# Stack rows laid out by token halves, and row maxima moved by GpSimd

## The edit

The scratch tensors `part_scr` and `pos_scr` and the stacks in SBUF get an axis for the half of the tokens, so that the row of one stack half (16 heads by 256 tokens, bfloat16) is 8 KB without a gap in DRAM and in SBUF; the stores of the parts now write pieces of 256 tokens. The inputs `x`, `ctx_t` and `masks` are laid out on the host so that each partition's share of a group is one run. The stores and loads of the row maxima are issued by GpSimd between its own operations, and no longer by SyncE. The operations on the engines work on the same elements through views with one more axis (left out below where only the view changes).

```diff
 def build(nc, x, ctx_t, masks, pos, slopes, w_attn, w_exp_t, w_con, up_bias, out_bias,
           up_factors, down_factors, up_mix, down_mix, ones, out):
-    part_scr = nc.dram_tensor("part_scr", (2, 2, PARTS, DM, GT), BF16).ap()
-    pos_scr = nc.dram_tensor("pos_scr", (2, PARTS, P, GT), BF16).ap()
+    part_scr = nc.dram_tensor("part_scr", (2, 2, 2, PARTS, DM, GT // 2), BF16).ap()
+    pos_scr = nc.dram_tensor("pos_scr", (2, 2, PARTS, P, GT // 2), BF16).ap()
...
-        stack_ = ((HEADS, GT), BF16)
+        stack_ = ((2, HEADS, GT // 2), BF16)
         (q_stack_0, k_stack_0, values_0, w2h, w2l, gh, gl) = region(
             "attend_mem", [stack_, stack_, ((GB, HEADS, VW), F32)],
...
                 def load_x(g, n_round):
-                    sp.dma_start(x_all[:, bass.ds(GB * g, GB), :],
-                                 x[bass.ds(GB * g, GB)].rearrange("b p n -> p b n")).then_inc(x_in[n_round], 16)
+                    sp.dma_start(x_all.rearrange("p b n -> p (b n)")[:, bass.ds(GB * DM * g, GB * DM)],
+                                 x[bass.ds(g, 1)].rearrange("g p n -> p (g n)")).then_inc(x_in[n_round], 16)
 
                 def load_ctx(g):
-                    sp.dma_start(ctx_raw[:], ctx_t[bass.ds(g, 1)].rearrange("g p k n -> p (g k) n"))\
+                    sp.dma_start(ctx_raw.rearrange("p k n -> p (k n)"), ctx_t[bass.ds(g, 1)].rearrange("g p n -> p (g n)"))\
                         .then_inc(ctx_in, 16)
 
...
-                        sp.dma_start(part_scr[g.start % 2, side, :, m * P:(m + 1) * P, :].rearrange("a p n -> p a n"),
-                                     parts[:, n]).then_inc(parts_stored[side], 16)
-
-                def store_max(g, b):
-
-
-                    wait_apart(sp, turn_free, turn_at("rows", g, b) + 1)
-                    sp.dma_start(max_scr[b], max_rows[:, b, :]).then_inc(max_stored[b], 16)
-
-                def load_max(g, b):
-
-                    wait_apart(sp, max_stored[b], 16 * (g.n + 1))
-                    sp.dma_start(q_stack[g.start % 2][SCORE_ROWS:SCORE_ROWS_M, :, b * P:(b + 1) * P],
-                                 max_scr[b].rearrange("(a h) n -> a h n", a=PARTS)).then_inc(max_in[b], 16)
+                        sp.dma_start(part_scr[g.start % 2, side, :, :, m * P:(m + 1) * P, :].rearrange("f a p n -> p (f a) n"),
+                                     parts[:, n].rearrange("p f a n -> p (f a) n")).then_inc(parts_stored[side], 16)
...
                     for side, st, pieces in ((0, q_stack[r], [(0, 0, 3), (3, 0, 2), (5, 0, 1)]),
                                              (1, k_stack[r], [(0, 0, 3), (3, 1, 2), (5, 2, 1)])):
-                        scr = part_scr[r, side].rearrange("a (i h) n -> (a i) h n", h=HEADS)
+                        scr = part_scr[r, side, half].rearrange("a (i h) n -> (a i) (h n)", h=HEADS)
+                        to = st[:, half].rearrange("p h n -> p (h n)")
                         for row, part, n in pieces:
-                            sp.dma_start(st[HD * row:HD * (row + n), :, tok], scr[HD * part:HD * (part + n), :, tok])\
+                            sp.dma_start(to[HD * row:HD * (row + n)], scr[HD * part:HD * (part + n)])\
                                 .then_inc(stack_in[r][half], 16)
                         row = 6 * HD + (PARTS if side == 0 else 0)
-                        sp.dma_start(st[row:row + PARTS, :, tok], pos_scr[side][:, bass.ds(HEADS * g.n, HEADS), tok])\
+                        pos_rows = pos_scr[side, half].rearrange("a h n -> a (h n)")
+                        sp.dma_start(to[row:row + PARTS],
+                                     pos_rows[:, bass.ds(HEADS * (GT // 2) * g.n, HEADS * (GT // 2))])\
                             .then_inc(stack_in[r][half], 16)
...
                 def step(butterfly, maxima, attend, project, value):
-                    def with_max(store=None, load=None):
-
-                        if maxima and store is not None:
-                            store_max(maxima, store)
-                        if maxima and load is not None:
-                            load_max(maxima, load)
-
-                    if attend:
-                        store_max(attend, GB - 1)
                     if project and project.start + 1 < G:
                         load_x(project.n + 1, (project.start + 1) % 2)
-                    if attend:
-                        load_max(attend, GB - 1)
                     if value and value.start == G - 1:
...
-                    with_max(store=0)
                     if value:
                         load_stacks(value, attend, 0)
-                    with_max(load=0)
-                    with_max(store=1)
                     if value:
                         load_stacks(value, attend, 1)
-                    with_max(load=1)
-                    with_max(store=2)
                     g = project
                     if g:
                         wait_apart(sp, mask_ready, g.n)
-                        sp.dma_start(mask_raw[:].rearrange("p s b n -> p (s b) n"),
-                                     masks[bass.ds(g.n, 1)].rearrange("g p s b n -> p (g s b) n"))\
+                        sp.dma_start(mask_raw.rearrange("p s b n -> p (s b n)"),
+                                     masks[bass.ds(g.n, 1)].rearrange("g p s n -> p (g s n)"))\
                             .then_inc(mask_in, 16)
-                    with_max(load=2)
...
                         for side in range(2):
-                            sp.dma_start(pos_scr[side].rearrange("a p n -> p a n"), posp[:, side]).then_inc(pos_stored, 16)
+                            sp.dma_start(pos_scr[side].rearrange("f a p n -> p (f a) n"),
+                                         posp[:, side].rearrange("p f a n -> p (f a) n")).then_inc(pos_stored, 16)
...
                         wait_apart(pool, part2_done, 4 * g.n + n + 1)
-                        nc.gpsimd.tensor_tensor(part(n, 2), rest[:, n % 2], part(n, 1), ALU.subtract)\
+                        nc.gpsimd.tensor_tensor(part(n, 2), halves(rest[:, n % 2]), part(n, 1), ALU.subtract)\
...
+                def store_max(g, b):
+
+
+                    wait_apart(pool, turn_free, turn_at("rows", g, b) + 1)
+                    pool.dma_start(max_scr[b], max_rows[:, b, :]).then_inc(max_stored[b], 16)
+
+                def load_max(g, b):
+
+                    wait_apart(pool, max_stored[b], 16 * (g.n + 1))
+                    pool.dma_start(q_stack[g.start % 2][SCORE_ROWS:SCORE_ROWS_M, b // 2, :, b % 2 * P:(b % 2 + 1) * P],
+                                 max_scr[b].rearrange("(a h) n -> a h n", a=PARTS)).then_inc(max_in[b], 16)
+
                 def step(butterfly, maxima, attend, project, value):
+                    if attend:
+                        store_max(attend, GB - 1)
+                    if attend and not maxima:
+                        load_max(attend, GB - 1)
                     if project and not maxima:
                         norm_rstd(pool, project.n)
                     for b in range(GB):
                         if maxima:
                             split_max(maxima, b)
+                        if maxima and attend and b == 0:
+                            load_max(attend, GB - 1)
+                        if maxima and b >= 2:
+                            load_max(maxima, b - 2)
+                        if maxima and 1 <= b:
+                            store_max(maxima, b - 1)
+                        if maxima and b == GB - 1:
+                            load_max(maxima, 2)
                         if value and b == 0:
...
-                            last = nc.tensor.matmul(dst[:, j * P:(j + 1) * P], keep[0:rows, h, tok],
-                                                    move[0:rows, h, tok], start=(not with_masks and j == 0), stop=(j == 3),
+                            last = nc.tensor.matmul(dst[:, j * P:(j + 1) * P], keep[0:rows, f, h, tok],
+                                                    move[0:rows, f, h, tok], start=(not with_masks and j == 0), stop=(j == 3),
...
-        "x": arr(x),
-        "ctx_t": arr(ctx_1024).reshape(G, GT, KD, P).transpose(0, 3, 2, 1),
-        "masks": np.stack([mask.transpose(0, 2, 1, 3), mask.transpose(0, 3, 1, 2)], 2),
+        "x": arr(x).reshape(G, GB, P, DM).transpose(0, 2, 1, 3).reshape(G, P, GB * DM),
+        "ctx_t": arr(ctx_1024).reshape(G, GT, KD, P).transpose(0, 3, 2, 1).reshape(G, P, KD * GT),
+        "masks": np.stack([mask.transpose(0, 2, 1, 3), mask.transpose(0, 3, 1, 2)], 2).reshape(G, P, 2, GB * P),
```

More of the change, by code:

```diff
@@ L151, in build @@
             "project_mem",
-            [((GB, DM), F32), tokens, tokens, ((2, GT), F32), ((KD, GT), F32), ((4, PARTS, GT), BF16), *[weight] * 4],
+            [((GB, DM), F32), tokens, tokens, ((2, GT), F32), ((KD, GT), F32), ((4, 2, PARTS, GT // 2), BF16), *[weight] * 4],
             [((HC, DM + 1), F32), ((HC, DM), F32), ((FACTOR_N,), F32), ((HC, DM + 1), F32), *[((HC, P), F32)] * 2])
@@ L166, in build @@
```

(50 more changed lines are left out.)

## What the kernel has to compute

```python
def _L0_xattn_ref(query, keys, values, W_q, W_k, W_v, W_o, query_pos, key_pos, mask):
    Q = (query @ W_q.T).reshape(b, q_len, 16, 16).transpose(0, 2, 1, 3)   # K, V alike
    scores = jnp.einsum('bhqd,bhkd->bhqk', Q, K) * scale
    scores = scores - slopes[None, :, None, None] * (query_pos[:, :, None] - key_pos[:, None, :])[:, None]
    scores = jnp.where(mask[:, None, :, :] == 0, -jnp.inf, scores)
    m = jnp.max(scores, axis=-1, keepdims=True)
    e = jnp.exp(scores - m)
    attn = e / (1.0 + jnp.sum(e, axis=-1, keepdims=True))
    out = jnp.einsum('bhqk,bhkd->bhqd', attn, V)
    return out.transpose(0, 2, 1, 3).reshape(b, q_len, 256) @ W_o.T

def _L0_ffn_ref(x, ...):
    h = butterfly(x @ W_exp + b_exp, up_weights, 1024)
    h = butterfly(gelu(h + up_bias), down_weights, 1024)
    return h @ W_con + b_con + down_bias

x = x + _L0_xattn_ref(_layernorm(x), ctx_1024, ctx_1024, ...)
x = x + _L0_ffn_ref(_layernorm(x), ...)
```

## The kernel as it stood

| | |
|---|---|
| time, median of 3 runs | 606.98 us (606.91 to 610.38) |
| profiled execution, its own time | 604.59 us |
| its span in the trace | 602.7 us |
| TensorE busy | 478.1 us (79%) |
| VectorE busy | 337.8 us (56%) |
| ScalarE busy | 292.1 us (48%) |
| GpSimd busy | 148.1 us (25%) |
| DMA | 84,377 packets, 65.84 MB, 80,099 packets under 2 KB |

### Profiler output for the unedited kernel

The page is one execution under the profiler, slowest core; times in us unless marked ns, Lnnn a source line. Parts: engine busy times, 40 slices in busy tenths (PEclk is TensorE's granted clock), DMA queues, the critical chain, the costliest instruction groups (busy, mean ns, idle before and its releaser), DMA issues. The chain is left out here.

```text
span 602.7 us, 11763 instructions
## 1 busy us (share of the span) xinstructions
PE 478.1 (79%) x4202; PEld 401.5 (67%) x4202; DVE 337.8 (56%) x687; ACT 292.1 (48%) x534; POOL 148.1 (25%) x314
## 2 busy tenths in 40 slices
PE   1755837887969869598646885879999999999996
PEld 1533625765857758477534654658999989999996
DVE  5873735666738647486348487453455355454442
ACT  2540324454536546365346574654455455555442
POOL 4331622324325233243211031002022021120210
PEclk9965878988978979889776987999999999999999
DMA  8879897796987969949679600000000001000001
GB/s 311 243 152 165 234 152 169 155 152 205 142 126 215 159 178 163 145 157 165 134 264 158 133 5 4 3 1 1 1 35 35 0 35 36 0 35 35 0 35 36
DMA packets 84377, 65.84 MB, mean 109 GB/s; under 512 B 7139, under 2 KB 80099, under 8 KB 84195
## 3 DMA queue, kind: packets, MB, share of 16 engines
q1 hardware_dynamic: 84340, 65.36, 53.2%
HBM read 47.39 MB, written 17.96 MB: 108 GB/s over the span
## 5 line engine op out<-in xcount | busy, mean ns | idle before, releaser
L824 DVE TENSOR_REDUCE neg_max<-psum 128x4 f32<-128x512 f32 x128 | 82.3, 684 | 85.8 <-PE psum L1013 85.6
L684 ACT ACTIVATE exps<-psum 128x512 f32<-128x512 f32 x128 | 68.9, 591 | 65.3 <-PE psum L1013 65.2
L1324 PEld LDWEIGHTS psum<-attend_mem,attend_mem 128*128 128x128 f32 x768 | 98.0, 191 | 3.3
L1324 PE MATMUL psum<-attend_mem,attend_mem 128*128 128x256 f32 x768 | 100.2, 283 | 0.0
L1312 PE MATMUL psum<-project_mem,value_mem 128*128 128x512 f32 x384 | 96.3, 392 | 1.4 <-PEq L467 1.4
L1278 DVE TENSOR_TENSOR attend_mem<-odd_stack_mem,attend_mem 128x512 fp32r<-128x512 f32 x64 | 49.7, 777 | 81.9 <-ACT attend_mem L1264 81.8
L1263 ACT ACTIVATE odd_stack_mem<-psum,hid_bias 128x512 f32<-128x512 f32 x64 | 44.1, 690 | 86.7 <-PE psum L1312 85.2
L1312 PEld LDWEIGHTS psum<-project_mem,value_mem 128*128 128x128 f32 x384 | 69.0, 189 | 13.8 <-issue 1.6
L1013 PE MATMUL psum<-attend_mem,attend_mem 102*128 102x128 bf16 (+1 forms) x512 | 50.0, 246 | 34.8 <-DMA attend_mem<-max_scr 29.6
L1013 PE MATMUL psum<-odd_stack_mem,odd_stack_mem 102*128 102x128 bf16 (+1 forms) x512 | 47.6, 241 | 31.4 <-DMA odd_stack_mem<-max_scr 19.6
L1013 PEld LDWEIGHTS psum<-attend_mem,attend_mem 102*128 102x128 bf16 (+1 forms) x512 | 38.2, 112 | 46.7 <-issue 33.3
(11 more groups left out here) (104 smaller groups left out, 776.9 us busy)
## 6 DMA issues: line engine op xcount, KB each, us to landing
part_scr<-project_mem SPq DMA_DIRECT2D x32, 384.0 KB, 3.6
attend_mem<-part_scr SPq DMA_DIRECT2D x16, 384.0 KB
odd_stack_mem<-part_scr SPq DMA_DIRECT2D x16, 384.0 KB
x_all<-in_x SPq DMA_DIRECT2D x8, 512.0 KB, 5.6
project_mem<-in_ctx_t SPq DMA_DIRECT2D x8, 512.0 KB, 4.7
value_mem<-in_masks SPq DMA_DIRECT2D x8, 512.0 KB, 6.7
attend_mem<-part_scr SPq DMA_DIRECT2D x16, 256.0 KB
odd_stack_mem<-part_scr SPq DMA_DIRECT2D x16, 256.0 KB
```

The costliest lines, as they stand in the source:

```text
L684: nc.scalar.activation(exps[i % 2][:, 4 * q:4 * q + 4, :].rearrange("p h n -> p (h n)"), SLOT[0][:, q, :], ACT.Exp).then_inc(bank_free[0][ ...
L824: nc.vector.tensor_reduce(neg_max[:, b, h:h + 4], SLOT[slot][:, q, :].rearrange("p (h n) -> p h n", n=P), AX_X, ALU.max, negate=True).then ...
L1324: last = nc.tensor.matmul(Y[b // 2][:, (b % 2) * DM:(b % 2 + 1) * DM], t[:, c % HID_BUFS, tok], w[:, c, :], start=(c == 0 and i == 0 and b ...
```

## Timing with the edit

Change in run time: +1.4%.

The changed kernel takes 613.42 us (median of 16 runs, 610.65 to 616.01), the kernel before 605.24 us in as many runs: ratio 1.0144, 95% interval 1.0117 to 1.017. It is slower by 1.4%. The profiled execution has a span of 611.1 us.

The account below looks back on a forecast made before the run. The prediction took the DMA engines as the limit from 40 to 345 us, with TensorE waiting. Per step 6.5 us of waits plus 2 us slow matmuls, less 2, over about 6.5 steps: 606.98 - 42 = 565 us, range 543 to 593.

Parts of the forecast that it names:

- The new layout relieves the transfers: In the attention, 40 to 345 us: 8 KB instead of 512-byte pieces bring the stack loads' transfer time well below the step.
- The waits for the maxima go, 6.5 us a step, and 2 us of slow matmuls behind them: In each attention step, TensorE's 6.5 us of waits go, plus about 2 us, by estimate, of slow score matmuls.
- The forecast's sum over the span, 62.5 us: TensorE's waits for the row maxima, 29.6 + 19.6 + 7.4 + 5.9 us; removing all would give about 545 us.
- GpSimd's order gives back 2 us a step: In each attention step, loads waiting for stores on GpSimd hold back the next split and third parts: 2 us taken back.
- A queue of its own would free the maxima: In the attention, the row maxima leave SyncE's queue, where they stood behind stack-load issues of 3.6 to 4.8 us.
- The two parts of the change, one gain: Layout and move to GpSimd priced together: 6.5 us in each of about 6.5 attention steps, 42 us.
- The other side: Slower case: GpSimd issues cost several us each, ordered waits delay maxima and third parts 10 us a step; 617 us; slower: 0.09.

## Looking back

### Why the prediction was wrong

The main cause of the measured outcome: GpSimd works in order, and the change put loads that wait for a store to land ahead of the split of the context, GpSimd's subtraction that makes the low part of the context, which TensorE needs for the keys. Beside the stack loads that wait is up to 9 us. GpSimd stood 59.7 + 49.4 = 109.1 us for these stores, and TensorE 44.4 us for the split behind them. With three of a step's eight issues put behind the split, and nothing else changed, TensorE's wait for the split was gone and the kernel took 582.18 us instead of 613.42. With every issue left where the change put it on GpSimd, but loads that wait for no store, it took 551.55 us; there the maxima's trip is off TensorE's path too.

- *The new layout relieves the transfers.* Right. The DMA engines' share from 160 to 200 us fell from 0.92 to 0.64 (to 0.76 with the layout alone, whose steps are shorter), three issues of a stack load hold SyncE for 1.2 us instead of 3.6 to 4.8, and the layout alone made the kernel 4.1% faster, 580.03 us. What of this gain comes from the faster transfers and what from the freed queue was not separated.
- *The waits for the maxima go, 6.5 us a step, and 2 us of slow matmuls behind them.* The waits mostly went: those of the matmuls for the maxima fell from 49.2 us to 17.6. The forecast's sum over the span, 62.5 us, had added the waits of the weight loads, which overlap those of the matmuls. But the time did not follow, since TensorE now waits for the split of the context instead; and its granted clock from 120 to 280 us is 0.84 where it was 0.90, so nothing shows the 2 us. With the layout alone a step fell by 3.4 us, from 38.8 to 35.4; the forecast had 8.5 for the layout and the move together.
- *GpSimd's order gives back 2 us a step.* This is the step of the forecast that failed. With the new layout in both, a step takes 43.1 us when GpSimd issues the maxima and 35.4 us when SyncE does: the move costs 7.7 us a step, and 33.4 us in all (613.42 against 580.03). The forecast named the danger, that a load waiting for its store holds back what stands behind it, but priced it at 2 us, from no row of such a wait and beside GpSimd's busy time, 13.53 us of 40. Its free time was of no use, since its instructions stand in line behind the wait. Two things were not put together. First, how long the store takes to land: the trace of the kernel before had it, a median of 5.9 us to landing, and SyncE itself waiting up to 6.4 us between a store and its load:

```profile
max_scr<-max_rows SPq DMA_DIRECT2D x32, 12.0 KB, 5.9
```
```profile
SPq L495 <- DMA max_scr<-max_rows: 31.1, 10, 6.4
```

  The distance from a store to its load on SyncE was read as time behind the stack loads' issues alone; in ten places SyncE waited for the landing, 31.1 us in all, and that wait moved with the loads to GpSimd. Second, what stands behind the wait: the forecast named the next split of the maxima and the third parts, and left out the low part of the context, the one that TensorE stands waiting for.
- *A queue of its own would free the maxima.* This was implied, and the store did not land much sooner for it. In the changed kernel the store from GpSimd still takes a median of 5.1 us to land, against 5.9 from SyncE:

```profile
max_scr<-max_rows POOLq DMA_DIRECT2D x32, 12.0 KB, 5.1
```

  With the loads of the stack rows cut to 512 bytes each, the median landing of the same store, from the same queue, was 2.2 us, GpSimd's waits of 7.76 and 4.31 us in a step fell to none and 1.90 us, and the kernel took 560.93 us in one run. So the store is slowed by what the DMA engines carry, not by whose queue it stands in. The Trainium skill says so in "DMA: Bandwidth & Descriptors", section "Issuing engines are not separate DMA queues": transfers issued by different engines end up on the same 16 DMA engines and interleave, and issuing from several only saves the issuer's time. The two medians agree with it.
- *The two parts of the change, one gain.* The forecast did not price the layout and the move apart. Alone, the layout gains 25.7 us (605.73 to 580.03) and the move to GpSimd loses 18.7 (605.73 to 624.47); together they lose 8.2. Added to the move, the layout gains only 11 us (624.47 to 613.42), while TensorE's wait for the context is shortened from 56.2 to 44.4 us in all. Nor did the move gain anything in the one other order that was tried: 582.18 us with three of the issues put later, 580.03 with the layout alone.
- *The other side.* The forecast did describe a loss, at 617 us, by issues that cost GpSimd several us each and waits in order that delay its work by 10 us a step, and gave it a chance of 0.09. The waits in order were the mechanism; the issues were not (0.54 and 0.71 us each), and what TensorE stood waiting for was the split of the context, not the maxima and the third parts. That 617 lies near 613.42 is in part luck: it sets a gain of 8.5 us a step against 10 lost over 6.5 steps, where the layout gained 3.4 and the move lost 7.7. And there are fewer such steps than that: four lost 15.3 us, and the start and the end of the attention gave 6.8 back. The chance was far too low for a wait that stood in the trace.

Left open: with the three issues put later the kernel took 582.18 us where 573 were expected, and GpSimd still stood 71.2 us for stores. Which of its later work this delays was not tried.

### What to carry to other kernels

A transfer issued by an engine that also computes can cost that engine the wait ahead of it, which here was far more than the issue (up to 9.1 us against 0.54 and 0.71): before moving a store and its load there, take the time from issue to landing under the load that runs beside it, and look at what stands next in that engine's order. GpSimd was busy 13.53 us of 40, and its free time paid for nothing behind a wait. A load that must wait for a store belongs behind the last work of the step that others wait for, or on an engine with nothing to compute.

### What the runs showed of the hardware

A 12 KB store that lands in 1.3 us from SyncE, or 1.6 from GpSimd, at the end of the attention, where no stack load is under way, took up to 8.1 us (kernel before) and 9.2 us (layout alone) from SyncE beside the stack loads, and up to 10.4 us from GpSimd (changed kernel). The end of the attention in the changed kernel:

```profile
389.35 0.53 POOL L630 DMA_DIRECT2D max_scr<-max_rows  x1 [7.50 <-ACT max_rows L699]
391.27 0.64 POOL L635 DMA_DIRECT2D odd_stack_mem<-max_scr  x1 [1.39 <-DMA max_scr<-max_rows]
```

Rows of 8 KB move more per busy share of the DMA engines than pieces of 512 bytes. From 120 to 280 us, the kernel before and then the kernel with the layout alone:

```profile
120.00:280.00 160.00, 130.69 (x1480) 107.92 (x1479) 101.37 (x212) 82.78 (x167) 55.43 (x141) 0.90 0.90 164
```
```profile
120.00:280.00 160.00, 137.23 (x1590) 111.29 (x1587) 103.27 (x217) 84.37 (x171) 60.00 (x156) 0.91 0.78 176
```

That is 164 / 0.90 = 182 GB/s at a full share against 176 / 0.78 = 226, although the stores of the parts went from 1 KB to 512-byte pieces. It is not the size alone. In the packets of these two traces, in the same window, a 512-byte piece of a stack load took 60.9 ns on its DMA engine (8.4 bytes per ns) and an 8 KB row 697.8 ns (11.7 bytes per ns), but the 512-byte pieces of the stores took 27.0 ns (19.0 bytes per ns). The Trainium skill, "DMA: Bandwidth & Descriptors", section "Specifications", gives 512 bytes as the least size for line rate. All of these pieces meet that size and their rates still differ more than twofold, so here it does not tell the rate of a load; why loads and stores differ was not tried.
